# PV matmuls in groups of two key steps, from a ring of 16 probability tiles

### Which function is being tuned?

```python
attn = jnp.einsum('bhqd,bhkd->bhqk', q, k) * scale
attn = jax.nn.softmax(attn, axis=-1)
out = jnp.einsum('bhqk,bhkd->bhqd', attn, v)
```

### What does the change do?

The PV matmuls are issued for two key steps at once, in every second step (`pv_place` gives None for odd steps; `values` runs over `s - 1` and `s`), always behind the third tile of the step (the fourth in the last, half-filled turn). The probability tiles lie in a ring of 16 (eight in `probs`, eight in a part of `early`) instead of 8, and the waits on `pv_done` count groups of two steps. The turn of the maxima loads all 128 columns of a zero-padded `negm` instead of 24.

```diff
+        ring = [*(probs[:, n, :] for n in range(8)),
+                *(early[:, NCH * KT * CH + n * CH:NCH * KT * CH + (n + 1) * CH] for n in range(8))]
...
-        negm = sb("negm", [P, 2, MROWS, ST], BF16)
+        negm128 = sb("negm", [P, 2, P], BF16)
+        negm = negm128[:, :, 0:MROWS * ST].rearrange("p h (r t) -> p h r t", r=MROWS)
...
-        turn = bank(7).bitcast(BF16)[0:MROWS * ST, 0:P]
+        turn = bank(7).bitcast(BF16)[:, 0:P]
...
         def pv_place(i, s):
-            if isinstance(i, int) and i >= PAIRS - 1:
-                return 2 if i < PAIRS else 3
-            return 2 if s % HALF == 1 else 1
+            if s % 2:
+                return None
+            return 3 if isinstance(i, int) and i == PAIRS else 2
...
-                pe.transpose(turn, negm[:, h].rearrange("p r t -> p (r t)"), eyeb[:]).then_inc(negmT, 1)
+                pe.transpose(turn, negm128[:, h], eyeb[:]).then_inc(negmT, 1)
...
             def values(i, k, s):
-                there = heads(i, s)
-                pe.wait_ge(exp_done, tile_count(i, 4 * s + 2 * there[-1][0] + 1))
-                if s == 0 and exists(i):
+                pe.wait_ge(exp_done, tile_count(i, 4 * s + 2 * heads(i, s)[-1][0] + 1))
+                if s == 1 and exists(i):
                     pe.wait_ge(vst_ready, i + 1)
-                if s % HALF == 0 and exists(i):
+                if s % HALF == 1 and exists(i):
                     ge(pe, o_ready, 2 * i - 1 + s // HALF)
-                for h, d, key in there:
-                    for c in range(2):
-                        g = 2 * h + c
-                        mm = pe.matmul(pv[32 * g:32 * g + 32, :], vst[:, (k + d) % 2, key, h, :],
-                                       probs[:, (4 * s + g) % 8, :], start=(key == 0), stop=(key == ST - 1))
+                for ss in (s - 1, s):
+                    for h, d, key in heads(i, ss):
+                        for c in range(2):
+                            g = 2 * h + c
+                            mm = pe.matmul(pv[32 * g:32 * g + 32, :], vst[:, (k + d) % 2, key, h, :],
+                                           ring[(4 * ss + g) % 16], start=(key == 0), stop=(key == ST - 1))
                 mm.then_inc(pv_done, 1)
...
-                act.wait_ge(pv_done, ST * (i + 1) + HALF * h)
+                act.wait_ge(pv_done, HALF * (i + 1) + 2 * h)
...
-                    ge(act, pv_done, ST * i + (s - 1))
+                    ge(act, pv_done, HALF * i + (s // 2 - 1))
+                    if isinstance(i, int) and i == 0 and s == 2:
+                        for m in range(2):
+                            act.wait_ge(stored[m], 64)
...
-                        act.activation(probs[:, m % 8, :], scoresT[bank_of(i, m)], ACT.Exp, scale=SCALE
+                        act.activation(ring[m % 16], scoresT[bank_of(i, m)], ACT.Exp, scale=SCALE
...
+            pool.memset(negm128[:, :, MROWS * ST:], 0.0)
...
-                after(pv_done, ST * (i - 1) + HALF)
+                after(pv_done, HALF * (i - 1) + 2)
```

More of the change, by code:

```diff
@@ L87, in ge @@
                 eng.wait_ge(s, value)
-        early = sb("early", [P, NCH * KT * CH + 2 * S], F32)
+        early = sb("early", [P, NCH * KT * CH + 2 * S + 3 * 2 * CH], F32)
         xT = early[:, 0:NCH * KT * CH].rearrange("p (c k t) -> p c k t", c=NCH, k=KT)
-        tab = early[:, NCH * KT * CH:].rearrange("p (s t) -> p s t", s=2)
+        tab = early[:, NCH * KT * CH:NCH * KT * CH + 2 * S].rearrange("p (s t) -> p s t", s=2)
+        part01 = early[:, NCH * KT * CH + 2 * S:].bitcast(BF16)
         rden = early[:, 0:KT * N].rearrange("p (k t) -> p k t", k=KT)
@@ L114, in layer @@
         wpT = wT[:, KT * 2 * F:].rearrange("p (f n) -> p f n", f=FT)
-        part01 = sb("part01", [P, 2 * 3 * 2 * CH], BF16)
+        ring = [*(probs[:, n, :] for n in range(8)),
+                *(early[:, NCH * KT * CH + n * CH:NCH * KT * CH + (n + 1) * CH] for n in range(8))]
         def quarters(x, y):
@@ L720, in copy_rows @@
                 ge(act, mrow[h], 16 * i)
-                act.activation(nmT[:, h], turn, ACT.Copy).then_inc(rows_copied, 1)
+                act.activation(nmT[:, h], turn[0:MROWS * ST], ACT.Copy).then_inc(rows_copied, 1)
             def copy_out(i, h):
-                act.wait_ge(pv_done, ST * (i + 1) + HALF * h)
+                act.wait_ge(pv_done, HALF * (i + 1) + 2 * h)
                 act.wait_ge(o_moved[h], 16 * 2 * (i + 1))
```

### Where does the old version spend its time?

The page is one execution under the profiler, slowest core; times in us unless marked ns, Lnnn a source line. Parts: engine busy times, 40 slices in busy tenths (PEclk is TensorE's granted clock), DMA queues, the critical chain, the costliest instruction groups (busy, mean ns, idle before and its releaser), DMA issues.

```text
span 585.7 us, 12061 instructions
## 1 busy us (share of the span) xinstructions
PE 552.1 (94%) x3141; PEld 218.8 (37%) x3156; DVE 482.2 (82%) x865; ACT 419.6 (72%) x726; POOL 219.8 (38%) x405
## 2 busy tenths in 40 slices
PE   8875999999999899999899999999999889999984
PEld 3333522222222222222222232232233256666654
DVE  4997999898988789889798898898853288888865
ACT  6434656878878588787787888878778567777672
POOL 1986601254343333334324343331351133333322
PEclk9996999999999899999999999999999999999999
DMA  8969614302302023021130220202200010000001
GB/s 285 343 148 234 142 20 148 62 7 60 65 8 61 6 59 63 7 59 42 24 64 6 59 58 12 59 7 67 64 6 6 11 39 18 19 18 18 20 18 37
DMA packets 25641, 35.86 MB, mean 61 GB/s; under 512 B 5504, under 2 KB 19200, under 8 KB 25600
## 3 DMA queue, kind: packets, MB, share of 16 engines
q1 hardware_dynamic: 25600, 35.41, 24.2%
HBM read 24.45 MB, written 8.52 MB: 56 GB/s over the span
## 4 chain that ended last, share of the span: by engine, by line
PE 84%; DVE 9%; issue 3%; ACT 2%; POOL 1%; DVEq 0%; POOLq 0%; ACTq 0%
PE psum L533 22%; PE psum L519 21%; PE psum L504 19%; PE psum L592 8%; PE psum L621 5%; PE psum L580 2%; DVE mx L834 2%; PE psum L490 2%; PE psum L609 2%; DVE resid L815 2%; PE psum L480 2%; DVE resid L822 1%; DVE probs L822 1%; PE psum L511 1%; DVE probs L815 1%
## 5 line engine op out<-in xcount | busy, mean ns | idle before, releaser
L834 DVE TENSOR_REDUCE mx<-psum 128x1 f32<-128x512 f32 x512 | 322.1, 683 | 45.9 <-PE psum L504 40.7
L768 ACT ACTIVATE probs<-psum 128x512 f32<-128x512 f32 x512 | 275.1, 598 | 83.4 <-PE psum L519 81.9
L504 PE MATMUL psum<-stage 96*128 96x512 bf16 x512 | 193.7, 385 | 10.8 <-DVE mx L834 7.4
L519 PE MATMUL psum<-stage 99*128 99x512 bf16 x512 | 193.5, 384 | 1.6 <-ACT probs L768 1.6
L533 PE MATMUL psum<-probs,vst 128*32 128x512 f32 x1024 | 140.8, 605 | 0.0
L519 PEld LDWEIGHTS psum<-stage 99*128 99x128 bf16 x512 | 49.5, 98 | 147.9 <-ACT probs L768 95.1
L504 PEld LDWEIGHTS psum<-stage 96*128 96x128 bf16 x512 | 49.8, 98 | 75.4 <-DVE mx L834 43.4
L592 PE MATMUL psum<-wT,stage 128*128 128x512 bf16 x241 | 55.1, 379 | 2.3 <-ACT osb L728 0.8
L1055 POOL TENSOR_TENSOR tq<-tsign 128x512 bf16<-128x512 bf16 x12 | 13.9, 1157 | 71.1 <-ACT tsign L778 71.1
L1018 POOL CAST negm<-nm 128x8 bf16<-128x8 f32 x32 | 6.1, 191 | 85.3 <-DVE nm L850 85.3
L533 PEld LDWEIGHTS psum<-probs,vst 128*32 128x32 f32 x1024 | 20.7, 108 | 46.1 <-issue 24.4
(11 more groups left out here) (85 smaller groups left out, 571.8 us busy)
## 6 DMA issues: line engine op xcount, KB each, us to landing
stage<-qk_parts SPq DMA_DIRECT2D x32, 192.0 KB, 3.7
stage<-qk_parts SPq DMA_DIRECT2D x32, 128.0 KB, 4.0
qk_parts<-part SPq DMA_DIRECT2D x8, 384.0 KB, 4.9
qk_parts<-wT SPq DMA_DIRECT2D x8, 384.0 KB, 4.7
early<-x_t SPq DMA_DIRECT2D x4, 512.0 KB, 7.6
attn<-w_gu SPq DMA_DIRECT2D x1, 2048.0 KB, 13.6
stage<-qk_parts SPq DMA_DIRECT2D x32, 64.0 KB, 4.1
resid<-x SPq DMA_DIRECT2D x2, 1024.0 KB, 7.1
```

The costliest lines, as they stand in the source:

```text
L504: pe.matmul(scores[turn_of(m)], qst[0:KROWS, kk, h, t * P:(t + 1) * P], kst[0:KROWS, kk, h, half * CH:(half + 1) * CH], start=True, stop=T ...
L519: pe.matmul(scoresT[bank_of(i, m)], kst[0:KROWS + MROWS, kk, h, key * P:(key + 1) * P], qst[0:KROWS + MROWS, kk, h, c * CH:(c + 1) * CH], ...
L768: act.activation(probs[:, m % 8, :], scoresT[bank_of(i, m)], ACT.Exp, scale=SCALE).then_inc(exp_done, 1)
L834: dve.tensor_reduce(mx[:, h, c // 2, c % 2:c % 2 + 1], scores[turn_of(m)], AX_X, ALU.max).then_inc(sc_used, 1)
```

### How fast was the old version?

| | before |
|---|---|
| time, median of 3 runs | 584.95 us (584.8 to 590.23) |
| span of the profiled execution | 585.7 us |
| TensorE matmul busy | 552.1 us (94%) |
| VectorE busy | 482.2 us (82%) |
| ScalarE busy | 419.6 us (72%) |
| TensorE busy from 300 to 400 us | 100.00 of 100 us |
| VectorE busy from 300 to 400 us | 89.74 of 100 us |
| maximum of one score tile, VectorE L834 | 683 ns, x512 |
| magnitudes of a quarter of a weight tile, VectorE L843 | 275 ns |
| exponential of one tile, ScalarE L768 | 598 ns, x512 |
| score matmul, L504 and L519 | 385 and 384 ns, x512 each |
| PV groups eight key steps apart, L533 | start at 300.91 and 324.24 us |

### What happened to the run time?

Run time went up by 5.6%.

The changed kernel takes 618.26 us (median of 4 runs, 616.19 to 621.61) against 584.91 us: a ratio of 1.0559, 95% interval 1.0524 to 1.0595. It is slower by some 33 us.

A forecast was written before the change was run, and what follows sets the result against it. TensorE was taken to bound attention, then wait for VectorE in long groups: +1.7, +0.6, +0.4, -0.5, about +2.2 us less small gains, so +2 us in some 14 turns, +28 us: 612 us, range 597 to 624.

The forecast's parts named there:

- TensorE bounds the kernel before: Attention stage, between 300 and 400 us: TensorE is busy all the time, score matmuls following each other every 0.22 us.
- The saving on TensorE, 0.2 us for two steps and a little for the wider turn: PV groups: two in one save an entry and an exit, 0.2 us per two steps; the wider turn saves a little more.
- 1.88 forecast: Long PV group on TensorE: 1.00 us for a group of one step, about 0.88 us added by the second half.
- VectorE's loop of eight tiles from one long group to the next, 6.13 us: Attention loop: the eighth tile waits for the fifth reduction, 6.13 us against 5.70, +1.7 us a turn.
- TensorE's answer to a reduction: Term of the loop between PV groups: 0.22 us after a reduction, ahead of 0.31 us to the group.
- +2.0 to 2.2 us a turn: Attention turns: about +2.2 us less small gains, taken as +2 us in each of some 14 turns, +28 us.
- At the turn's edge, where a tile has its bank from only two tiles back, +0.6 us: Turn's edge in attention: a tile has a bank only two tiles back, just ahead of a PV group, +0.6 us.
- for two reductions of magnitudes in the loop, +0.4: VectorE in the attention loop: two magnitude reductions fall into it, +0.4 us a turn.
- The turns of the maxima were to vanish in the waits: Turns of the maxima on TensorE: some 0.5 us of the 23.33 us vanish in the new waits, -0.5 us.
- Only VectorE was put into the sum: Attention loop: the forecast counted TensorE's waits for VectorE's reductions and gave no term for ScalarE.
- Prologue and feed-forward stay; the last turn gains about 1 us.: Outside the repeated turns: prologue and feed-forward unchanged; the last turn, without maxima, gains about 1 us.
- The forecast's best case for the change: VectorE keeps up; TensorE saves 0.2 us in 64 groups, 0.15 in 32 turns: near 567 us; faster by over 1%, 0.10.

### Why was the prediction right, and which of its steps missed?

The forecast was 612 us, 27 more than before; the changed kernel took 618.26 us, 33 more. The cause of the loss is the length of the PV group set against three banks of score tiles for each of the engines that empty them: while TensorE runs a long group, VectorE and ScalarE use up their tiles, and TensorE then waits until banks come free, so that a turn takes 25.04 us instead of 23.33. With the grouping alone undone, the ring of 16 tiles and the padded turn kept, the kernel took 582.25 us; with it, 618.26. With maxima and exponentials over half of the columns, so that VectorE and ScalarE refill the loop faster, the same long groups took 572.04 us. TensorE does save time by the grouping, and loses more of it waiting. That it is the three banks that are too few is read from the trace, where the eighth tile behind a group waits for the fifth reduction; no run had more banks.

- **TensorE bounds the kernel before.** Right in the loop: with VectorE's and ScalarE's work on a tile cut to about 0.6 of its time, the kernel before still took 23.29 us a turn instead of 23.33.
- **The saving on TensorE, 0.2 us for two steps and a little for the wider turn.** Nearly right. Padding the turn of the maxima alone gave 0.40 us a turn, against some 0.3 forecast. With both engines cut, the long groups and the padded turn together gave 23.29 - 22.24 = 1.05 us; that leaves 0.65 us for four groups, 0.16 for two steps. The long group measured 1.85 us, against 1.88 forecast.
- **VectorE's loop of eight tiles from one long group to the next, 6.13 us.** The mechanism was right, one term was mis-sized. TensorE's answer to a reduction was taken as 0.22 us from the trace of before, from the end of a reduction at 309.20 us to a matmul at 309.42. But there the matmul stood 0.22 us behind another one, as score matmuls do without any wait:

```profile
309.20 0.38 PE L519 MATMUL psum<-stage 99*128 99x512 bf16 x1
```

Where TensorE really waits, it answers in 0.06 us, and the loop takes 5.96 us. Four loops a turn made this 0.68 us too large, and ScalarE's loop, left out, gave 0.22 back; so +2.0 to 2.2 us a turn was forecast, and 25.04 - 23.33 = 1.71 us measured.
- **At the turn's edge, where a tile has its bank from only two tiles back, +0.6 us; for two reductions of magnitudes in the loop, +0.4.** Right: the distances between groups at those places are 6.56 and 6.34 us, 0.60 and 0.38 above 5.96. The turns of the maxima were to vanish in the waits and did: with the exponentials halved, a stretch with one and a stretch without both took 5.96 us.
- **Only VectorE was put into the sum.** This step missed: ScalarE's loop over its own three banks, exponentials and copy-outs, was left out, and it is nearly as long. It sets one of the four distances between groups in a turn (6.18 us, with the copy-out of the sums between the exponentials), and it is what the kernel falls back on when VectorE is relieved: with the maxima alone halved it took 594.65 us, with the exponentials alone halved 612.79, with both 572.04. The gains are 23.6, 5.5 and 46.2 us; the two together give more than their sum, as either loop hides what is gained on the other.
- **"Prologue and feed-forward stay; the last turn gains about 1 us."** The feed-forward stayed: 124.25 and 124.23 us from the last copy-out of the sums to the end. The other two missed. The first copy-out comes 3.3 us later (102.54 us against 99.20), in a first turn that has five tiles of maxima in a step; with the maxima halved it came at 94.86 us, with the exponentials halved at 101.70, so VectorE's loop brings it. A part of it may be the clock, which stood at 0.50 from 75.6 to 79.0 us in the changed kernel, and there at full speed in the kernel before and with the maxima halved; no run separates the two. The last full turn, without maxima, took 23.12 us instead of 21.21; with the exponentials halved it took 21.48, so 1.64 of the 1.91 us are ScalarE's loop, the one left out, and the rest stays open.

The sum by the two traces, from copy-out to copy-out: +3.3 us up to the first, +24.5 in the thirteen turns that follow (22.2 of it 13 times 1.71, the rest mostly at the two returns of the loop), +2.4 in the last two turns, +0.7 up to the last copy-out, together the 30.9 us between the profiled spans (585.7 and 616.5 us). The forecast of +28 us came from turns taken too dear and ends taken too cheap; the errors partly cancelled, and that the number came as near as it did is in part luck.

The forecast's best case for the change, a kernel near 567 us with TensorE at its own pace, is what the kernel with both engines cut comes near to, 572 us. It was about the right price of the gain, under a condition that three banks do not meet.

The Trainium skill states the gain that was sought: "TensorEngine Tiling (Array Packing)", Key Properties, says that a change of tiling mode drains TensorE. The runs fit it: with both engines cut, half as many changes between the score matmuls and the PV matmuls on 32 columns saved 0.16 us for each change there and back that was spared. That a drain is what takes this time, no run here shows, nor whether one lies behind the turn of the maxima, where score matmuls are 0.47 us apart around 24 columns of weights and 0.28 around 128. And "Perfetto Trace Analysis", Optimization Strategy, says that the same gap, repeating on the engine that should be saturated, can mean that there isn't enough SBUF or PSUM for the next tile. The trace agrees here too, for PSUM: in turn after turn of the changed kernel, the second stretch between groups has the same waits of TensorE's weights for VectorE, one of 0.33 and three of 0.42 us. More room in SBUF alone gained nothing: with the ring doubled and the grouping undone the kernel took 582.25 us, with the old ring and the padded turn 582.12.

### What carries over to other kernels?

Before work on a saturated engine is put into longer groups, write down the loop through each engine that it feeds: the group's length, the answer time, and as many of the consumer's operations as lie between two groups less the banks ahead. A group longer than the consumer can bridge from its banks turns the saved set-up into waits, even if every engine has idle time on average. Do this for all consumers, since the second longest loop takes over when the longest is shortened; and take the answer time from a place where the engine really waits.

### What did the runs show of the hardware that was not expected?

The loop that holds the turns returns to its start twice in the execution, and there VectorE stood for more than 2 us, in the kernel before (2.37 and 2.28) and in the changed one (2.31 and 2.39), with nothing that the profile shows it waiting for. From the timeline of the changed kernel:

```profile
305.47 1.29 DVE L840 TENSOR_REDUCE mx<-psum 128x1 f32<-128x512 f32 x2 [2.39 <-issue]
306.22 0.10 PEld L507 LDWEIGHTS psum<-stage 96*128 96x128 bf16 x1 [2.73 <-DVE mx L840]
306.22 0.39 PE L507 MATMUL psum<-stage 96*128 96x512 bf16 x1 [2.44 <-DVE mx L840]
```

TensorE stood for 2.44 us, and behind it the granted clock fell: 0.50 of full speed, 1.2 GHz, from 309.0 to 311.1 us, where score matmuls follow each other every 0.42 us instead of 0.22, and full speed again from 311.1. In the windows view, with the clock behind the five engines:

```profile
309.00:311.10 2.10, 2.10 (x9) 0.73 (x6) 0.97 (x3) 1.40 (x3) 0.00 (x0) 0.50 0.00 0
```

The kernel before does the same at its first return (TensorE idle for 1.81 us, clock 0.58 from 194.0 to 198.1); at its second, TensorE stood for 1.72 us, and the clock stayed at full speed. By the copy-outs of the sums, the two returns cost the kernel before some 5.8 us over undisturbed turns and the changed one some 7.5, so the main difference doesn't lie there. What VectorE does in those 2.3 to 2.4 us stays open.
